# A GRU layer with a routed feed-forward on one core: the first expert weights arrive in four parts and are split inside the recurrence

## The chip, the cores and the metric

The kernel runs on 1 core of a Trainium2 chip. The metric is the device time of one execution in microseconds (us). Engines are written PE (TensorE), DVE (VectorE), ACT (ScalarE), POOL (GpSimd) and SP (SyncE); SP issues most of the transfers here, POOL issues those with an address per row.

## The reference

Two sublayers, each added to its input. The second sends every token to one of 8 experts.

```python
# x: (16, 256, 128) f32, so 4096 tokens of 128; W (384, 128); gate_w (8, 128); w1 (8, 128, 512); w2 (8, 512, 128)
gates = einsum('bsd,hd->bsh', layernorm(x), W)          # forget, input, hidden
...                                                      # log-space form of
h_t = F_t * h_(t-1) + (1 - F_t) * g(hidden_t)            # along the 256 steps of a sequence
x = x + h
tokens = layernorm(x)
expert = argmax(tokens @ gate_w.T)                       # one of 8
out = gelu(tokens @ w1[expert]) @ w2[expert]             # every token by its own expert
x = x + out
```

(The line on h_t is the recurrence that the reference's cumulative log sums amount to.) All inputs and the output are float32.

## The kernel before

**Phase 1, the recurrence.** The 4096 tokens are 32 tiles of 128, in 8 blocks of 4 tiles (512 tokens, two sequences). Everything is written out by hand for each engine, with semaphores between engines; each engine runs its own list in order. The loop `for p in STEPS` takes two blocks a step, a = 2p and b = 2p + 1, and finishes the two blocks of the step before. There are 4 such steps and a fifth that only finishes. In step p ACT runs `sigmoids(a)`, `sigmoid_x(a)`, `normalise(a + 2)` (four activations), `sigmoids(b)`, `sigmoid_x(b)`, `turned(a + 2)`, `normalise(b + 2)`, a load of the table for logarithms, `logs(a)`, `logs(b)`, `turned(b + 2)` (lines 285 to 334). DVE runs `candidate(a)` and `candidate(b)`, between and around them the scans, the residuals and the routing of the blocks before, and at the end of the step `smaller` and `difference` of a and b (lines 457 to 484). In step 0 DVE takes the statistics of blocks 4 to 7 before the first `smaller` (line 480). `smaller(a)` reads what `logs(a)` wrote; the first gate product of the next step on PE (line 562) needs `smaller(a)`, so a step cannot begin before the last one's `smaller(a)`.

**Routing.** After the blocks of a unit (2 blocks, the last two units 1 block each), `choose` and `send` on DVE write `place`, the row of a DRAM buffer for each token. POOL then issues one scatter per tile (line 247, `rows_by_expert<-row,place`), 32 in all. After the last unit DVE computes a chain of tiny vectors (lines 490 to 507): where each expert's region ends (`fill_at`, signalled by `fillers_ready`) and which region each of 39 slots of 128 rows reads (`slot_at`, signalled by `slots_ready`). SP writes 8 fillers of 128 rows (line 195), then waits for `slots_ready`, for all fillers and for all 32 scatters, and only then loads the first rows of the slots (line 202, `xg<-rows_by_expert`).

**The first expert weights.** `w1` (2 MB) is loaded by one transfer after x (line 189), then `w2`. For the first product, w1 is split into two bf16 tensors: `w1h`, its rounded value, on ACT (line 339), and `w1l`, w1 minus w1h, on DVE (line 512). Each is made in four pieces of 128x1024. ACT makes its four after the fifth step of the recurrence, DVE makes its four after the tiny vectors.

**Phase 2, the experts.** For each of 39 slots: statistics and normalisation, a transpose, three bf16 products with w1h and w1l for each quarter (lines 655 to 657), gelu, four products with w2 (line 669), the residual, and a scatter of 128 rows by POOL (line 254). PE waits for `w1l_done` of 4 before the first slot (line 645).

Of the kernel before, what the change touches and what calls it, by code (L numbers as in the profile page):

```python
# [5 lines left out]
def build_gru_and_routed_ffn(nc, x_in, W_in, gate_w_in, w1_in, w2_in, out):  # L6
    f32, bf16, i32 = mybir.dt.float32, mybir.dt.bfloat16, mybir.dt.int32
    ALU, ACT, AX = mybir.AluOpType, mybir.ActivationFunctionType, mybir.AxisListType
# [30 lines left out]
    with ctx:  # L39
# [6 lines left out]
        def sem(name):  # L46
            return ctx.enter_context(nc.semaphore(name))
# [96 lines left out]

        RANKS = 3 * UT * E

        names = """ident_zero ident_done before_one pool_consts dve_consts W_loaded gw_loaded w1_loaded
        w2_loaded gw_steps gw_centred WT_ready WT_sb stats aggr ve_done negm_done rstd_done norm xT_ready xT_sb
        fi_done gx_done lgx_done sig_done sx_done ln_done low_done nd_done F_done g_done v_done scan_done hT_ready
        lgh_done x2_done route onehot ranks_used run_done rank_ready place_done w1h_done w1l_done  # L150
# [1 line left out]
        xh_done xl_done up_done gelu_done down_done y_done rows_scattered""".split()  # L152
        s = {n: sem(n) for n in names}
        x_loaded = [sem(f"x_loaded{b}") for b in range(NB)]
        rows_loaded = [sem(f"rows_loaded{g}") for g in range(NG)]
        scattered = [sem(f"scattered{k}") for k in range(RING)]

# [18 lines left out]
        @block.sync  # L176
        def _(sp):
            def places(at):

                return nc.values_load_multi_w_load_instructions(  # L180
                    at, engines=[mybir.EngineType.SP], min_val=0, max_val=E * REGION - P,
                    skip_runtime_bounds_check_because="counts of T tokens, kept below the last region's end by VectorE")[1]

            sp.dma_start(x[:, 0:BT, :], x_tiles[:, 0:BT, :]).then_inc(x_loaded[0], 16)
            sp.dma_start(W_nat[:], W_in.rearrange("(g p) d -> p g d", p=P)).then_inc(s["W_loaded"], 16)
            sp.dma_start(gw_nat[:], gate_w_in).then_inc(s["gw_loaded"], 16)
            for b in range(1, NB):
                sp.dma_start(x[:, tiles(b), :], x_tiles[:, tiles(b), :]).then_inc(x_loaded[b], 16)
            sp.dma_start(w1[:].rearrange("p (e f) -> p e f", e=E), w1_in.rearrange("e d f -> d e f")).then_inc(s["w1_loaded"], 16)
            sp.dma_start(w2[:].rearrange("p (e c d) -> p e c d", e=E, c=FC),  # L190
                         w2_in.rearrange("e (c p) d -> p e c d", p=P)).then_inc(s["w2_loaded"], 16)

            sp.wait_ge(s["fillers_ready"], 1)
            for e, at in enumerate(places(fill_at[0:1, :])):
                sp.dma_start(rows[bass.ds(at, P), :], filler[:]).then_inc(s["fillers_stored"], 16)
            sp.wait_ge(s["slots_ready"], 1)
            next_rows = places(slot_at[0:1, 0:GROUP])
            sp.wait_ge(s["fillers_stored"], 16 * E)
            sp.wait_ge(s["rows_scattered"], 16 * NT)
            for g in range(NG):  # L200
                for m, at in enumerate(next_rows):
                    sp.dma_start(xg[g * GROUP + m][:], rows[bass.ds(at, P), :]).then_inc(rows_loaded[g], 16)
                if g + 1 < NG:
                    next_rows = places(slot_at[0:1, (g + 1) * GROUP:(g + 2) * GROUP])
# [62 lines left out]
        @block.scalar  # L267
        def _(act):
            act.preload_act_table_set("sigmoid_and_others")

            def normalise(b):
                wait(act, "rstd_done", 2 * b + 2)
                wait(act, "xT_ready", b - 1)
                for t in range(BT):
                    n = b * BT + t
                    ins = act.activation(xn[:, b % 2, t], x[:, n], ACT.Identity, bias=shift[:, n:n + 1], scale=rstd[:, n:n + 1])  # L276
                ins.then_inc(s["norm"], 1)

            def turned(b):
                wait(act, "xT_ready", b + 1)  # L280
                wait(act, "lgx_done", b - 1)
                wait(act, "gx_done", b - 1)
                act.activation(xnT[:, b % 2], T2[:], ACT.Copy).then_inc(s["xT_sb"], 1)

            def sigmoids(b):
                wait(act, "fi_done", b + 1)
                act.activation(sig[:, b % 2], FI[b % 2][:], ACT.Sigmoid).then_inc(s["sig_done"], 1)  # L287

            def sigmoid_x(b):
                wait(act, "gx_done", b + 1)  # L290
                wait(act, "g_done", b - 1)
                act.activation(sx[:, b % 2], GX[:], ACT.Sigmoid).then_inc(s["sx_done"], 1)  # L292

            def forget(b):
                wait(act, "nd_done", b + 1)
                wait(act, "scan_done", b - 1)
                act.activation(keep[:, b % 2], nd[:, b % 2], ACT.Sigmoid).then_inc(s["F_done"], 1)

            def logs(b):
                wait(act, "sig_done", b + 1)  # L300
                act.activation(sig[:, b % 2], sig[:, b % 2], ACT.Ln, bias=tiny[:, 0:1]).then_inc(s["ln_done"], 1)

            act.wait_ge(s["WT_ready"], 1)
            act.activation(WT[:].rearrange("p g h -> p (g h)"), T1[:, 0:3 * H], ACT.Copy)
            act.activation(gwT[:], T1[:, 3 * H:3 * H + E], ACT.Copy).then_inc(s["WT_sb"], 1)
            act.wait_ge(s["dve_consts"], 1)
            normalise(0)
            normalise(1)
            turned(0)
            turned(1)  # L310

            for p in STEPS:
                a, b = 2 * p, 2 * p + 1
                if p > 0:
                    act.preload_act_table_set("sigmoid_and_others")
                    forget(a - 2)
                if p < NP:
                    sigmoids(a)
                if p > 0:
                    forget(b - 2)  # L320
                if p < NP:
                    sigmoid_x(a)
                    if p + 1 < NP:
                        normalise(a + 2)
                    sigmoids(b)
                    sigmoid_x(b)
                    if p + 1 < NP:
                        turned(a + 2)
                        normalise(b + 2)
                    act.preload_act_table_set("natural_log_exp_and_others")  # L330
                    logs(a)
                    logs(b)
                    if p + 1 < NP:
                        turned(b + 2)

            act.wait_ge(s["w1_loaded"], 16)
            for c in range(4):
                c4 = slice(c * E * F // 4, (c + 1) * E * F // 4)
                act.activation(w1h[:, c4], w1[:, c4], ACT.Copy).then_inc(s["w1h_done"], 1)
            act.preload_act_table_set("gelu_and_others")  # L340

            for n in FFN_STEPS:
                if is_slot(n):
                    wait(act, "up_done", n + 1)
                    wait(act, "down_done", n - 2)
                    act.activation(hid[:, n % 3], PU[n % 3], ACT.Gelu).then_inc(s["gelu_done"], 1)  # L346
                if is_slot(m := n + 2):
                    wait(act, "xg_turned", m + 1)
                    wait(act, "up_done", m - 2)
                    act.activation(xh[:, m % 3], PX[m % 2], ACT.Copy).then_inc(s["xh_done"], 1)  # L350
# [3 lines left out]
        def _(dve):  # L354
# [26 lines left out]
            def difference(b):  # L381
                wait(dve, "low_done", b + 1)
                dve.tensor_tensor(nd[:, b % 2], sig[:, b % 2, 0], sig[:, b % 2, 1], ALU.subtract).then_inc(s["nd_done"], 1)

            def candidate(b):
                wait(dve, "sx_done", b + 1)
# [70 lines left out]
            for p in STEPS:  # L457
# [4 lines left out]
                    values(b - 2)  # L462
                if p < NP:
                    candidate(a)
                if p > 0:
                    recurrence(b - 2)
                    residual(a - 2)
                    if p == NP:
                        choose(NU - 2)
                        send(NU - 2)  # L470
                if p < NP:
                    candidate(b)
                if p > 0:
                    residual(b - 2)
                    choose(p - 1 if p < NP else NU - 1)
                    send(p - 1 if p < NP else NU - 1)
# [28 lines left out]
            after(dve.scalar_tensor_tensor(at_f[:], in_e[:], float(P), e_row[:], ALU.mult, ALU.add))  # L505

            dve.tensor_scalar(slot_at[:], at_f[:], fill_f[0:1, E - 1:E], None, ALU.min).then_inc(s["slots_ready"], 1)

            for c in range(4):
                c4 = slice(c * E * F // 4, (c + 1) * E * F // 4)  # L510
                dve.wait_ge(s["w1h_done"], c + 1)
                dve.tensor_tensor(w1l[:, c4], w1[:, c4], w1h[:, c4], ALU.subtract).then_inc(s["w1l_done"], 1)


            for n in FFN_STEPS:
                if is_slot(m := n - 3):
# [182 lines left out]
```

## Time and profile before

| | |
|---|---|
| median of 3 runs | 197.29 us (194.66, 197.29, 197.36) |
| the profiled execution | 195.01 us, its span 193.0 us |
| PE busy | 134.5 us (70%) |
| PE weight loads | 108.2 us (56%) |
| DVE busy | 110.0 us (57%) |
| ACT busy | 89.6 us (46%) |
| POOL busy | 104.6 us (54%) |
| mean granted PE clock | 0.824 of full speed |

The span is what the profiler recorded; the run's time holds 2.0 us around it. No engine is busy all the time, because the two phases have different limits. The shares say little about a change that only moves work; the rows further down are of single places in time, with the start of an instruction or a group, its length, and in brackets how long its engine had idled and what ended that.

### The profile page before, as it was taken

The numbers are of one execution on the slowest core, as the hardware profiler recorded it, in microseconds if no ns is written. First come the engines' busy times: TensorE is split into PE (matmuls) and PEld (weight loads), VectorE is DVE, ScalarE is ACT, GpSimd is POOL, SyncE is SP. The second block draws the span as 40 slices with busy tenths as digits, with TensorE's granted clock in tenths as the row PEclk, the third lists the DMA queues.
The fourth block names the chain that finished last, engine by engine and source line by source line (L and its number), as shares of the span: only waits on it lengthen the run. The fifth ranks groups of instructions, "written<-read, shape, count | busy, mean of one in ns | idle before, by whom it ended". The sixth has DMA issues, their size and how long they took to land. (4 is left out here: it accounts for less than half of the span.)

```text
span 193.0 us, 3921 instructions
## 1 busy us (share of the span) xinstructions
PE 134.5 (70%) x1124; PEld 108.2 (56%) x1124; DVE 110.0 (57%) x397; ACT 89.6 (46%) x166; POOL 104.6 (54%) x146
## 2 busy tenths in 40 slices
PE   7659519975992994056100189999999999999900
PEld 2235304852581473055000088999999999999900
DVE  0901399668748965995891465565564556544200
ACT  2365794789659647591000044434434443443200
POOL 4570084006742860677783242777777777786630
PEclk9988975995897599555555559999999999999985
DMA  4999800000110110011140332444301011111000
GB/s 127 299 357 331 233 0 5 0 2 27 41 41 0 55 58 0 27 43 55 64 128 27 90 79 69 129 116 111 82 30 42 19 46 41 37 41 57 3 0 0
DMA packets 15778, 14.05 MB, mean 73 GB/s; under 512 B 2172, under 2 KB 12679, under 8 KB 15760
## 3 DMA queue, kind: packets, MB, share of 16 engines
q1 hardware_dynamic: 13488, 9.60, 17.9%
q0 software_dynamic: 2272, 4.22, 6.7%
q8 instruction: 10, 0.16, 0.3%
q14 instruction: 8, 0.07, 0.1%
HBM read 9.07 MB, written 5.20 MB: 74 GB/s over the span
## 5 line engine op out<-in xcount | busy, mean ns | idle before, releaser
L247 POOL DMA_INDIRECT rows_by_expert<-row,place x32 | 37.4, 1168 | 34.1 <-DVE place L445 25.3
L254 POOL DMA_INDIRECT out_dram<-yo,xg x39 | 38.6, 989 | 12.4 <-issue 9.6
L346 ACT ACTIVATE hid<-FI 128x512 f32<-128x512 f32 x39 | 23.3, 598 | 40.1 <-PE FI L657 39.1
L655 PE MATMUL FI<-xh,w1h 128*128 128x128 bf16 x156 | 31.4, 227 | 0.7 <-DVE xl L537 0.6
L656 PE MATMUL FI<-xl,w1h 128*128 128x128 bf16 x156 | 31.0, 224 | 0.0
L657 PE MATMUL FI<-xh,w1l 128*128 128x128 bf16 x156 | 31.0, 224 | 0.0
L562 PE MATMUL FI<-xnT,WT 128*128 128x512 f32 x32 | 22.3, 836 | 8.7 <-DVE sig L379 8.7
L537 DVE TENSOR_TENSOR xl<-T,xh 128x128 bf16<-128x128 f32 x39 | 11.4, 291 | 29.2 <-ACT xh L350 29.0
L661 PE MATMUL T<-ident,xn 128*128 128x128 f32 x39 | 11.3, 294 | 16.8 <-DVE xn L524 16.8
L350 ACT ACTIVATE xh<-T 128x128 bf16<-128x128 f32 x39 | 10.5, 271 | 23.3 <-PE T L661 23.3
L655 PEld LDWEIGHTS FI<-xh,w1h 128*128 x156 | 15.7, 100 | 4.0 <-issue 1.7
L656 PEld LDWEIGHTS FI<-xl,w1h 128*128 x156 | 15.8, 101 | 0.4
L562 PEld LDWEIGHTS FI<-xnT,WT 128*128 128x128 f32 x32 | 7.5, 259 | 15.1 <-issue 10.9
L524 DVE TENSOR_SCALAR xn<-xg,mv,rstd 128x128 f32<-128x128 f32 x39 | 14.5, 373 | 2.1 <-POOL rstd L262 2.1
L657 PEld LDWEIGHTS FI<-xh,w1l 128*128 x156 | 15.7, 100 | 0.0
L661 PEld LDWEIGHTS T<-ident,xn 128*128 128x128 f32 x39 | 5.8, 148 | 16.8 <-issue 16.8
L388 DVE SCALAR_TENSOR_TENSOR cand<-GX,sx 128x512 f32<-128x512 f32 x8 | 5.5, 688 | 16.7 <-ACT sx L292 16.7
L669 PE MATMUL GX<-w,hid 128*128 x104 | 14.4, 282 | 0.0
L669 PE MATMUL FI<-w,hid 128*128 x104 | 13.8, 276 | 0.0
L669 PE MATMUL R<-w,hid 128*128 x104 | 13.8, 276 | 0.0
L287 ACT ACTIVATE sig<-FI 128x1024 f32<-128x1024 f32 x8 | 8.2, 1024 | 10.8 <-PE FI L562 10.7
L276 ACT ACTIVATE xn<-x,shift,rstd 128x128 f32<-128x128 f32 x32 | 13.1, 487 | 0.0
(110 smaller groups left out, 284.8 us busy)
## 6 DMA issues: line engine op xcount, KB each, us to landing
xg<-rows_by_expert SPq DMA_DIRECT2D x39, 64.5 KB, 1.9
x<-in_L_attn_x_t_dram SPq DMA_DIRECT2D x8, 256.0 KB, 4.9
w<-in_L_ffn_w_dram SPq DMA_DIRECT2D x1, 2048.0 KB, 9.8
out_dram<-yo,xg POOLq DMA_INDIRECT x39, 2.2
rows_by_expert<-filler SPq DMA_DIRECT2D x8, 64.5 KB, 3.3
rows_by_expert<-row,place POOLq DMA_INDIRECT x32, 2.4
W_nat<-in_L_attn_W_dram SPq DMA_DIRECT2D x1, 192.0 KB, 3.1
gw_nat<-in_L_ffn_gate_w_dram SPq DMA_DIRECT2D x1, 4.0 KB
```

What stands on the lines that cost most here:

```text
L247: pool.indirect_dma_start(rows, bass.IndirectOffsetOnAxis(place[:, t:t + 1], 0), row[:, t, :], None, bounds_check=last_row, oob_is_err=Fal ...
L254: pool.indirect_dma_start(out_rows, bass.IndirectOffsetOnAxis(xg[n - 4][:, D:D + 1].bitcast(i32), 0), yo[r][:], None, bounds_check=last_to ...
L276: ins = act.activation(xn[:, b % 2, t], x[:, n], ACT.Identity, bias=shift[:, n:n + 1], scale=rstd[:, n:n + 1])
L346: act.activation(hid[:, n % 3], PU[n % 3], ACT.Gelu).then_inc(s["gelu_done"], 1)
L524: dve.tensor_scalar(xn2[:, m % 3], xg[m][:, 0:D], mv2[:, m, 0:1], rstd2[:, m:m + 1], ALU.subtract, ALU.mult).then_inc(s["norm2"], 1)
L537: dve.tensor_tensor(xl[:, m % 3], PX[m % 2], xh[:, m % 3], ALU.subtract).then_inc(s["xl_done"], 1)
L562: ins = pe.matmul(FI[b % 2][:, k], WT[:, k], xnT[:, b % 2], start=True, stop=True)
L655: pe.matmul(o, hi, xh[:, n % 3], start=True, stop=False)
L656: pe.matmul(o, hi, xl[:, n % 3], start=False, stop=False)
L657: ins = pe.matmul(o, lo, xh[:, n % 3], start=False, stop=True)
L661: pe.transpose(PX[m % 2], xn2[:, m % 3], ident[:]).then_inc(s["xg_turned"], 1)
L669: ins = pe.matmul(PY[m % 3], hid[:, m % 3, c * P:(c + 1) * P], w2[:, bass.ds(w + c * D, D)], start=(c == 0), stop=(c == FC - 1))
```

## The change

The single transfer of w1 becomes four, of two experts each, at the same place in SP's list, each with a semaphore of its own. The four pieces of `w1h` are made on ACT in steps 0 and 1 of the recurrence, one after `normalise(a + 2)` and one after `sigmoid_x(b)`. The four pieces of `w1l` are made on DVE in the same steps: piece 0 after `candidate(a)` of step 0, piece 1 after `candidate(b)` of step 0, piece 2 before and piece 3 after `candidate(b)` of step 1. Sizes and forms of the instructions stay as they were, and each piece of w1l waits for its piece of w1h.

```diff
+        w1_loaded = [sem(f"w1_loaded{c}") for c in range(4)]
...
-            sp.dma_start(w1[:].rearrange("p (e f) -> p e f", e=E), w1_in.rearrange("e d f -> d e f")).then_inc(s["w1_loaded"], 16)
+            w1_parts = w1[:].rearrange("p (e f) -> p e f", e=E)
+            for c in range(4):
+                e2 = slice(c * E // 4, (c + 1) * E // 4)
+                sp.dma_start(w1_parts[:, e2], w1_in[e2].rearrange("e d f -> d e f")).then_inc(w1_loaded[c], 16)
...
+            def high_half(c):
+                c4 = slice(c * E * F // 4, (c + 1) * E * F // 4)
+                act.wait_ge(w1_loaded[c], 16)
+                act.activation(w1h[:, c4], w1[:, c4], ACT.Copy).then_inc(s["w1h_done"], 1)
...
                     sigmoid_x(a)
                     if p + 1 < NP:
                         normalise(a + 2)
+                    if p < 2:
+                        high_half(2 * p)
                     sigmoids(b)
                     sigmoid_x(b)
+                    if p < 2:
+                        high_half(2 * p + 1)
...
-            act.wait_ge(s["w1_loaded"], 16)
-            for c in range(4):
-                c4 = slice(c * E * F // 4, (c + 1) * E * F // 4)
-                act.activation(w1h[:, c4], w1[:, c4], ACT.Copy).then_inc(s["w1h_done"], 1)
...
+            def low_half(c):
+                c4 = slice(c * E * F // 4, (c + 1) * E * F // 4)
+                dve.wait_ge(s["w1h_done"], c + 1)
+                dve.tensor_tensor(w1l[:, c4], w1[:, c4], w1h[:, c4], ALU.subtract).then_inc(s["w1l_done"], 1)
...
                     candidate(a)
+                    if p == 0:
+                        low_half(0)
...
+                    if p == 1:
+                        low_half(2)
                     candidate(b)
+                    if p < 2:
+                        low_half(2 * p + 1)
...
-            for c in range(4):
-                c4 = slice(c * E * F // 4, (c + 1) * E * F // 4)
-                dve.wait_ge(s["w1h_done"], c + 1)
-                dve.tensor_tensor(w1l[:, c4], w1[:, c4], w1h[:, c4], ALU.subtract).then_inc(s["w1l_done"], 1)
```

ACT's list in step 0, from `sigmoid_x(0)` to `turned(3)`, before the change (`sx` is written by `sigmoid_x`, `xn` by `normalise`, `xnT` by `turned`, `sig<-FI` by `sigmoids`, `sig<-sig,tiny` by `logs`):

```order
L292 ACTIVATE sx<-GX 128x512
L276 ACTIVATE xn<-x,shift,rstd 128x128 x4
L287 ACTIVATE sig<-FI 128x1024
L292 ACTIVATE sx<-GX 128x512
L283 ACTIVATE xnT<-T 128x512
L276 ACTIVATE xn<-x,shift,rstd 128x128 x4
L330 ACT_TABLE_LOAD
L301 ACTIVATE sig<-sig,tiny 128x1024 x2
L283 ACTIVATE xnT<-T 128x512
```

The same place in the changed kernel:

```order
L296 ACTIVATE sx<-GX 128x512
L280 ACTIVATE xn<-x,shift,rstd 128x128 x4
L319 ACTIVATE w1h<-w 128x1024
L291 ACTIVATE sig<-FI 128x1024
L296 ACTIVATE sx<-GX 128x512
L319 ACTIVATE w1h<-w 128x1024
L287 ACTIVATE xnT<-T 128x512
L280 ACTIVATE xn<-x,shift,rstd 128x128 x4
L343 ACT_TABLE_LOAD
L305 ACTIVATE sig<-sig,tiny 128x1024 x2
L287 ACTIVATE xnT<-T 128x512
```

Two activations of 128x1024 stand ahead of the logarithms now. Step 1 has the same two insertions.

DVE's list in step 1, from the scan of block 1 to the first row of `choose(0)`, before the change (`cand` is written by `candidate`, `row` by `residual`):

```order
L402 SCALAR_TENSOR_TENSOR h<-keep,val 128x256 x2
L407 TENSOR_TENSOR row<-x,T 128x4x128
L388 SCALAR_TENSOR_TENSOR cand<-GX,sx 128x512
L407 TENSOR_TENSOR row<-x,T 128x4x128
L425 TENSOR_TENSOR lg_h<-R,rstd 128x64
```

In the changed kernel:

```order
L416 SCALAR_TENSOR_TENSOR h<-keep,val 128x256 x2
L421 TENSOR_TENSOR row<-x,T 128x4x128
L397 TENSOR_TENSOR w1l<-w,w1h 128x1024
L402 SCALAR_TENSOR_TENSOR cand<-GX,sx 128x512
L397 TENSOR_TENSOR w1l<-w,w1h 128x1024
L421 TENSOR_TENSOR row<-x,T 128x4x128
L439 TENSOR_TENSOR lg_h<-R,rstd 128x64
```

One subtraction stands on each side of `candidate(3)` now, and the second is ahead of the residual of block 1 and of the routing of unit 0.

## Rows read from the trace of the kernel before

**Rows 1.** Busy time by stretch: us, PE, PEld, DVE, ACT, POOL, granted clock, DMA share, GB/s.

```profile
120.00:130.00 10.00, 10.00 (x122) 9.54 (x121) 5.77 (x30) 4.22 (x12) 7.47 (x10) 1.00 0.42 112
```

**Rows 2.** Timeline of DVE between the phases: start, length, instruction, count, idle before.

```profile
97.56 4.61 DVE L512 TENSOR_TENSOR w1l<-w,w1h 128x1024 bf16<-128x1024 f32 x4
107.62 0.68 DVE L532 BATCH_NORM_STATS2 st<-xg 128x6 f32<-128x128 f32 x3 [5.45 <-DMA xg<-rows_by_expert]
```

**Rows 3.** Timeline of ACT between the phases.

```profile
82.46 3.88 ACT L339 ACTIVATE w1h<-w 128x1024 bf16<-128x1024 f32 x4
...
110.90 0.49 ACT L350 ACTIVATE xh<-T 128x128 bf16<-128x128 f32 x2 [23.26 <-PE T L661]
```

**Rows 4.** Timeline of POOL: scatters of the last three units.

```profile
78.44 0.97 POOL L247 DMA_INDIRECT rows_by_expert<-row,place  x1 [6.82 <-DVE place L445]
...
83.72 1.51 POOL L247 DMA_INDIRECT rows_by_expert<-row,place  x1 [0.30 <-issue]
...
97.03 0.98 POOL L247 DMA_INDIRECT rows_by_expert<-row,place  x1 [0.30 <-issue]
98.31 4.72 POOL L247 DMA_INDIRECT rows_by_expert<-row,place  x1 [0.30 <-issue]
```

**Rows 5.** Timeline of DVE beside the scatter of 83.72.

```profile
83.71 0.67 DVE L394 SCALAR_TENSOR_TENSOR val<-keep,cand 128x512 f32<-128x512 f32 x1
```

**Rows 6.** Timeline of SP: the fillers' issues and the first load of rows.

```profile
95.42 4.01 SPq L195 DMA_DIRECT2D rows_by_expert<-filler  x8
104.69 7.18 SPq L202 DMA_DIRECT2D xg<-rows_by_expert  x10
```

**Rows 7.** Line 247, the scatter issued at 98.31: issue to landing.

```profile
DMA to landing us min/median/max: 6.2/6.2/6.2
```

**Rows 8.** Line 247, the scatter issued at 97.03.

```profile
DMA to landing us min/median/max: 4.9/4.9/4.9
```

**Rows 9.** Line 195, the last filler, issued at 99.10.

```profile
DMA to landing us min/median/max: 3.5/3.5/3.5
```

**Rows 10.** Line 195, all eight fillers.

```profile
DMA to landing us min/median/max: 2.0/3.3/3.6
```

**Rows 11.** Timeline of ACT in step 0 of the recurrence.

```profile
17.95 1.64 ACT L276 ACTIVATE xn<-x,shift,rstd 128x128 f32<-128x128 f32 x4
20.02 1.02 ACT L287 ACTIVATE sig<-FI 128x1024 f32<-128x1024 f32 x1 [0.43 <-PE FI L562]
21.77 0.60 ACT L292 ACTIVATE sx<-GX 128x512 f32<-128x512 f32 x1 [0.73 <-PE GX L567]
22.27 0.59 ACT L283 ACTIVATE xnT<-T 128x512 f32<-128x512 f32 x1
```

**Rows 12.** Timeline of DVE in step 0.

```profile
22.41 0.69 DVE L388 SCALAR_TENSOR_TENSOR cand<-GX,sx 128x512 f32<-128x512 f32 x1 [3.61 <-ACT sx L292]
23.01 0.86 DVE L369 BATCH_NORM_STATS2 st<-x 128x6 f32<-128x128 f32 x4
...
27.72 1.19 DVE L379 TENSOR_TENSOR sig<-sig,FI 128x1024 f32<-128x1024 f32 x1
```

**Rows 13.** Timeline of PE: the first gate products of step 1.

```profile
29.05 3.75 PE L562 MATMUL FI<-xnT,WT 128*128 128x512 f32 x4 [3.96 <-DVE sig L379]
```

**Rows 14.** Timeline of ACT in step 1.

```profile
39.53 0.60 ACT L292 ACTIVATE sx<-GX 128x512 f32<-128x512 f32 x1 [2.01 <-PE GX L567]
```

**Rows 15.** Timeline of DVE in step 1.

```profile
40.16 0.69 DVE L388 SCALAR_TENSOR_TENSOR cand<-GX,sx 128x512 f32<-128x512 f32 x1 [1.70 <-ACT sx L292]
40.77 0.68 DVE L407 TENSOR_TENSOR row<-x,T 128x512 f32<-128x512 f32 x1
...
44.63 1.22 DVE L379 TENSOR_TENSOR sig<-sig,FI 128x1024 f32<-128x1024 f32 x1 [0.46 <-ACT sig L301]
```

**Rows 16.** Line 189, the single transfer of w1, issued at 7.07.

```profile
DMA to landing us min/median/max: 9.8/9.8/9.8
```

**Rows 17.** Line 190, the transfer of w2, issued at 8.13.

```profile
DMA to landing us min/median/max: 15.8/15.8/15.8
```

More of the change, by code:

```diff
@@ L145, in build_gru_and_routed_ffn @@
         RANKS = 3 * UT * E
-        names = """ident_zero ident_done before_one pool_consts dve_consts W_loaded gw_loaded w1_loaded
+        names = """ident_zero ident_done before_one pool_consts dve_consts W_loaded gw_loaded
         w2_loaded gw_steps gw_centred WT_ready WT_sb stats aggr ve_done negm_done rstd_done norm xT_ready xT_sb
```

## The prediction

> **What bounds the kernel now.** I read the busy time by stretch first. In phase 2 PE is busy for 10.00 of every 10.00 us at full granted clock [rows 1], and nothing in the change touches that phase, so the question is when it starts. The timelines around the gap between the phases come next. DVE's four pieces of w1l run from 97.56 to 102.17, and DVE then still idles for 5.45 us until the first rows have landed, at 107.62 [rows 2]. ACT's four pieces of w1h end at 86.34 and ACT has no work until 110.90 [rows 3]. So neither group is itself what phase 2 waits for. What it waits for is SP's first load of rows, at 104.69 [rows 6], and SP waits there for all scatters and all fillers. The last scatter is the late one: POOL issues it at 98.31, it takes 4.72 us where the one before took 0.98 [rows 4], and it lands 6.2 us after its start, at 104.5 [rows 7], 0.2 us before SP goes on.
>
> Why 4.72? It starts while w1l runs and ends 0.86 us after w1l has ended (103.03 against 102.17). The scatter of 83.72 does the same on a small scale: it starts 0.01 us after a DVE operation on two SBUF tensors, which ends at 84.38, and ends at 85.23, 0.85 us after it, with 1.51 us where others need 0.97 [rows 4, 5]. I read it so: a scatter that starts beside such an operation waits for its end and then takes its usual time. The four w1l follow each other without a gap (4 x 1.15 = 4.61), so the scatter gets in only behind the last.
>
> Before that, POOL is the path. It waits 6.82 us for the places of unit 2, starts at 78.44 and then issues 16 scatters one after the other up to 98.31 [rows 4]. Whatever delays the recurrence delays 78.44, and all behind it, by as much. Within the recurrence the chain from one step to the next passes through `smaller(a)`: PE idles 3.96 us for it before the first products of step 1 [rows 13].
>
> **The change, part by part.**
>
> *Four transfers for one.* SP issues three more, all before it has anything else to do until 95.42 [rows 6]. The single transfer landed at 7.07 + 9.8 = 16.9 [rows 16]. A quarter should not land later than the whole, and x, queued before, is not moved. The first piece of w1h is wanted at 17.95 + 1.64 = 19.6 [rows 11]. I cost this at nothing. If the cover of 2.7 us is gone, ACT stands still with `sigmoids(1)` behind it (a rival below). w2 may land a little later than 23.9 [rows 17], against a need after 110.
>
> *Step 0.* A piece of w1h costs 3.88 / 4 = 0.97 us [rows 3], a piece of w1l 4.61 / 4 = 1.15 [rows 2]. Piece 0 on ACT starts at 19.6 and pushes `sigmoids(1)` from 20.02 to 20.6. That is absorbed, for `sigmoid_x(1)` waited 0.73 us more for PE [rows 11]. Piece 0 on DVE runs from 20.6 to 21.8, inside DVE's 3.61 us of idle time that ends at 22.41 [rows 12]. It is free. Piece 1 is not. On ACT it starts at 22.27, where `turned(2)` stood [rows 11], and ends at 23.2. DVE waits for it with the statistics of four blocks queued behind: piece 1 of w1l ends at 24.4, and the statistics start then and not at 23.01 [rows 12], 1.4 us late. They run without a gap up to `smaller(0)` at 27.72 [rows 12], so `smaller(0)` comes at 29.1. ACT's logarithms are only 0.97 late and were ready before. **Step 0: +1.4.**
>
> *Step 1.* Piece 2 on ACT delays `sigmoids(3)` by up to 0.97, but `sigmoid_x(3)` had idled 2.01 us for PE [rows 14]. Piece 2 on DVE needs 1.15 of the 1.70 us before `candidate(3)` [rows 15]. Free both. Piece 3 on ACT starts when `sigmoid_x(3)` ends (40.1 in the old times) and ends at 41.1; all the rest of ACT's step is 0.97 late. On DVE piece 3 ends at 42.2, and the residual at 40.77 and the routing of unit 0 come 1.4 to 1.5 us late. `smaller(2)` had idled 0.46 us for the logarithms [rows 15], so it comes later by the larger of 0.97 (ACT) and 1.45 - 0.46 = 0.99 (DVE). **Step 1: +1.0.** The scatters of unit 0 are late too, but POOL idled 6.82 us before unit 2 [rows 4]. Sum for the recurrence: **+2.4**. Bounds: if only ACT's part counted, 2 x 0.97 = 1.9; if the whole pair did both times, 2 x (0.97 + 1.15) = 4.2.
>
> *The end of phase 1.* The w1h pieces free ACT where it was idle: 0. The w1l pieces free DVE where it was idle too, but also the last scatter. With 0.97 instead of 4.72 us it could land at 104.5 - 3.75 = 100.8 in old times. Then something else is last: the last filler, issued at 99.10, landed 3.5 us later, at 102.6 [rows 9], and that had nothing to do with DVE's list as far as I see. Also, the scatter of 97.03, not slowed on POOL, landed after 4.9 us [rows 4, 8], so among the fillers a scatter lands late. By that row the last scatter lands at 98.31 + 4.9 = 103.2. I take 103.2, the nearest row in time and kind: 104.5 - 103.2 = **-1.3**. Bounds: 0 if the scatter stays as slow; at most 104.5 - (99.10 + 2.0) = -3.4, with fillers as quick as their fastest [rows 10].
>
> Here a page bears on it. The Trainium skill, SBUF — State Buffer, section "Who interferes with whom", says that a `tensor_tensor` with both inputs in SBUF contends only with GpSimd's reads, and that it did not stall descriptor generation in their probe. By that page the gain would be 0 and the sum +2.4. The trace speaks against it: the two scatters end 0.86 and 0.85 us behind the end of such operations. No sum hangs on it.
>
> **Sum:** +2.4 - 1.3 = **+1.1 us**. The profiled execution would go from 195.01 to 196.1; it lies 2.3 below the median of the runs. On the median it is 197.29 + 1.1 = **198.4 us**.
>
> **The rivals.**
>
> A. *More comes back at the end.* If the last filler and scatter landed late only because of w1l, the gain is up to 3.4, the net +2.4 - 3.4 = -1.0: 196.3. For: both late landings, 4.9 and 3.5, fall beside w1l. Against: the fillers are issued by SP, and nothing of DVE's stands between their issue and their landing. Chance 0.20.
>
> B. *The last scatter is slow from another cause*, the eight fillers that SP issues from 95.42 to 99.43 [rows 6]. Then it stays slow, nothing comes back, and the net is +2.4: 199.7. Against: the scatter of 97.03 began among the fillers and took 0.98 on POOL [rows 4]. Chance 0.08, the page's rule counted in it.
>
> C. *Slower by over 2%: the weights come late.* Four transfers might share the engines with w2 and with each other. If the first part landed only with w2, at 23.9 [rows 17], ACT would wait 4.3 us from 19.6, with `sigmoids(1)`, `sigmoid_x(1)` and `turned(2)` behind it, and step 0 would be late by about 4.3 + 1.4 = 5.7. The net is 5.7 + 1.0 - 1.3 = +5.4: 202.7. It decides when part 0 lands after 19.6, and costs its lateness one for one. Against: the whole of w1 was there at 16.9 with w2 queued behind it. Chance 0.06.
>
> D. *The recurrence absorbs the pieces.* PE's idle 3.96 us is no slack, since it ends with `smaller`; I see none, but the shift could be only ACT's 1.9 or less. The net is +0.5 or below, under 197.8. Chance 0.08.
>
> My forecast, between +0.5 and +2.2, has 0.50, and 0.08 is left for what none of these covers.
>
> **The numbers.** A measurement tells about 2% from no change here, 3.9 us. Forecast, A, B and D all lie within that, C beyond. Of the 0.08 outside them I give half to a gain over 3.9 us, for which no row has the source, and half to a recurrence that loses the whole 4.2 or a little more. So faster 0.04, same 0.86, slower 0.10. The range must hold A and B, and the runs of one kernel already lie 2.7 us apart: from 194.66 with no change, 194.6, to 197.36 + 2.4 and another 0.8 for a costlier step, 200.6.
>
> **What would show it.** Right: the last scatter takes about 0.97 us on POOL and SP's first load stands 0.2 us behind the last landing, with the last scatter or filler landing 4 to 5 us after the scatter's start; POOL's wait for unit 2 ends near 80.9; the first products of step 1 start near 30.5; ACT never waits for weights. The forecast is wrong if `sigmoids(1)` follows a wait on a transfer (C), if the last scatter is still over 4 us (B), if its landing takes 2.4 us (A), or if POOL starts unit 2 before 80 or after 82.

## The result: 1.0% slower, and the profile after

The changed kernel takes 196.73 us (median of 20 runs, 194.41 to 199.43), the kernel before 195.29 (median of 20, 192.82 to 197.36). The ratio is 1.0095, 95% interval [1.0063, 1.0127], so +1.9 us (1.2 to 2.5). The medians are of all runs, while the ratio compares only runs in the faster of the two states that a kernel's executions fall into. The ratio is clear of 1 and within 2%. The forecast was +1.1 us, and no change by over 2%.

The tail of phase 1 on POOL in the changed kernel, with its first and its last scatter of the last three units, in place of [rows 4]:

```profile
82.28 0.97 POOL L251 DMA_INDIRECT rows_by_expert<-row,place  x1 [7.22 <-DVE place L459]
...
87.56 1.51 POOL L251 DMA_INDIRECT rows_by_expert<-row,place  x1 [0.31 <-issue]
...
100.86 0.99 POOL L251 DMA_INDIRECT rows_by_expert<-row,place  x1 [0.30 <-issue]
102.16 0.97 POOL L251 DMA_INDIRECT rows_by_expert<-row,place  x1 [0.30 <-issue]
```

The last scatter takes 0.97 us and not 4.72. The unit starts 3.84 us later than in [rows 4]. SP's fillers and first load, for [rows 6]:

```profile
99.28 4.01 SPq L199 DMA_DIRECT2D rows_by_expert<-filler  x8
107.02 4.88 SPq L206 DMA_DIRECT2D xg<-rows_by_expert  x7
```

The load comes 2.33 us later (104.69 before). So of 3.84 us some 1.5 came back at the end. DVE in steps 0 and 1, for [rows 12, 15]:

```profile
20.76 1.22 DVE L397 TENSOR_TENSOR w1l<-w,w1h 128x1024 bf16<-128x1024 f32 x1 [1.79 <-ACT w1h L319]
22.64 0.69 DVE L402 SCALAR_TENSOR_TENSOR cand<-GX,sx 128x512 f32<-128x512 f32 x1 [0.66 <-ACT sx L296]
23.58 1.23 DVE L397 TENSOR_TENSOR w1l<-w,w1h 128x1024 bf16<-128x1024 f32 x1 [0.26 <-ACT w1h L319]
24.73 0.86 DVE L378 BATCH_NORM_STATS2 st<-x 128x6 f32<-128x128 f32 x4
...
29.43 1.19 DVE L388 TENSOR_TENSOR sig<-sig,FI 128x1024 f32<-128x1024 f32 x1
...
39.72 1.22 DVE L397 TENSOR_TENSOR w1l<-w,w1h 128x1024 bf16<-128x1024 f32 x1
41.50 0.69 DVE L402 SCALAR_TENSOR_TENSOR cand<-GX,sx 128x512 f32<-128x512 f32 x1 [0.56 <-ACT sx L296]
42.44 1.23 DVE L397 TENSOR_TENSOR w1l<-w,w1h 128x1024 bf16<-128x1024 f32 x1 [0.25 <-ACT w1h L319]
```

Pieces 0 and 2 end before the `candidate` behind them could start (DVE still idles 0.66 and 0.56 us). Piece 1 holds the statistics back, and `smaller(0)` (29.43) is 1.7 us later; 0.2 of it lay ahead of the pieces already, for ACT's `normalise(2)` starts at 18.14 here and at 17.95 in [rows 11]. On ACT the first piece of w1h starts as soon as `normalise(2)` is done, with no wait for weights:

```profile
18.14 1.64 ACT L280 ACTIVATE xn<-x,shift,rstd 128x128 f32<-128x128 f32 x4
19.68 1.04 ACT L319 ACTIVATE w1h<-w 128x1024 bf16<-128x1024 f32 x1
...
40.87 0.60 ACT L296 ACTIVATE sx<-GX 128x512 f32<-128x512 f32 x1 [1.09 <-PE GX L581]
```

What the prediction did not have stands in the granted clock. Busy time by stretch, first the kernel before, step 2 (columns as in [rows 1], the granted clock is the third from the end):

```profile
43.50:50.00 6.50, 4.16 (x11) 1.92 (x9) 5.83 (x10) 4.75 (x6) 4.59 (x4) 0.50 0.09 31
50.50:60.00 9.50, 8.32 (x55) 6.32 (x53) 5.78 (x14) 7.31 (x15) 4.47 (x4) 1.00 0.10 35
```

and the changed kernel, step 2:

```profile
44.50:54.00 9.50, 7.31 (x23) 3.75 (x23) 7.96 (x18) 7.51 (x9) 5.41 (x5) 0.50 0.08 28
54.50:64.50 10.00, 8.08 (x60) 6.18 (x60) 6.16 (x17) 7.09 (x13) 3.29 (x3) 1.00 0.08 26
```

PE goes down to its lower level (0.50, 1.2 GHz) once around each change of step, among its waits for `xn`, the routing and `smaller`, and the low stretch runs on into the new step. It lasted 6.8 us in each of the steps 1 to 3 of the kernel before, and in the changed one 6.8 in steps 1 and 3 and 10.2 in step 2. In step 2 it goes on under the third gate product and the logits, as PE's rows show:

```profile
48.34 3.75 PE L576 MATMUL FI<-xnT,WT 128*128 128x512 f32 x4 [1.79 <-DVE sig L388]
51.88 1.91 PE L581 MATMUL GX<-xnT,WT 128*128 128x512 f32 x2
53.59 1.39 PE L586 MATMUL R<-gwT,xnT 128*128 128x8 f32 x8
```

The second and the third group took 1.31 and 0.95 us in step 2 before.

Step 3 has its share too, with a stretch as long as before that lies later. The first 10 us from `smaller(4)`, before and changed:

```profile
61.64:71.64 10.00, 8.63 (x31) 4.97 (x32) 8.08 (x11) 6.45 (x8) 7.85 (x8) 0.72 0.15 48
64.98:74.98 10.00, 8.64 (x26) 4.62 (x27) 8.17 (x11) 6.13 (x8) 7.87 (x8) 0.67 0.15 48
```

A granted clock of 0.72 over 10 us is 5.6 us at the lower level, 0.67 is 6.6 us. In step 3 `GX` took 1.34 us before and takes 1.86 now.

### The profile page after: what moved, and what is told of

Read it like the earlier page. It is cut to its first block and busy times, and to the rows that moved or that the text cites. A ratio compares the mean times of both kernels' runs of the same rounds, so it can differ in the third digit from the quotient of the medians.

```text
span 195.6 us, 3924 instructions
## 1 busy us (share of the span) xinstructions
PE 136.8 (70%) x1124; PEld 109.6 (56%) x1124; DVE 110.5 (57%) x397; ACT 89.5 (46%) x166; POOL 100.6 (51%) x146
## 5 line engine op out<-in xcount | busy, mean ns | idle before, releaser
L251 POOL DMA_INDIRECT rows_by_expert<-row,place x32 | 33.4, 1043 | 36.5 <-DVE place L459 27.7
L546 DVE BATCH_NORM_STATS2 st<-xg 128x6 f32<-128x128 f32 x39 | 8.8, 280 | 8.7 <-DMA xg<-rows_by_expert 8.7
L683 PEld LDWEIGHTS FI<-w,hid 128*128 128x128 f32 x104 | 13.1, 198 | 0.0
## 6 DMA issues: line engine op xcount, KB each, us to landing
xg<-rows_by_expert SPq DMA_DIRECT2D x39, 64.5 KB, 1.9
rows_by_expert<-filler SPq DMA_DIRECT2D x8, 64.5 KB, 3.5
```

Source lines behind the costliest of these rows:

```text
L251: pool.indirect_dma_start(rows, bass.IndirectOffsetOnAxis(place[:, t:t + 1], 0), row[:, t, :], None, bounds_check=last_row, oob_is_err=Fal ...
L683: ins = pe.matmul(PY[m % 3], hid[:, m % 3, c * P:(c + 1) * P], w2[:, bass.ds(w + c * D, D)], start=(c == 0), stop=(c == FC - 1))
```

## The experiments

Times of whole kernels spread by 2.4% between executions (192.8 to 197.4 for the kernel before), so the ratios below settle about 1 us at best. The traces settle tenths where the low stretches agree. For them I use five marks: the starts of `smaller(0)`, `smaller(2)`, `smaller(4)`, `smaller(6)` on DVE and, at the end, the distance from the last scatter's start to SP's first load.

**Second traces of both kernels** (no edit).

> The kernel before, unchanged, for a second trace of it. In the first trace the distances of smaller(0), smaller(2), smaller(4), smaller(6) on DVE were 16.9, 17.0, 16.4 us. If the changed kernel's longer steps 2 and 3 (18.0 and 16.9) come from how long PE's clock stays at its lower level in an execution and not from the change, such distances vary between traces of one kernel by some tenths up to 1 us.

> The changed kernel, unchanged, for a second trace of it. Theory 1: smaller(0) at 29.1 to 30.0 and smaller(2) about 2.4 us later than before as in the first trace, but the steps 2 and 3 need not be 18.0 and 16.9 us again; with 17.0 and 16.4 POOL starts unit 2 near 80.8 and the span is near 194. Rival (the change itself makes those steps longer): they are 18.0 and 16.9 again, and POOL starts unit 2 at 82.3.

| trace | smaller(0) | (2) | (4) | (6) | last scatter | SP's load | distance |
|---|---|---|---|---|---|---|---|
| before | 27.72 | 44.63 | 61.64 | 78.08 | 98.31 | 104.69 | 6.38 |
| before, second | 27.74 | 44.92 | 62.06 | 78.56 | 98.56 | 105.06 | 6.50 |
| changed | 29.43 | 46.98 | 64.98 | 81.92 | 102.16 | 107.02 | 4.86 |
| changed, second | 29.27 | 46.75 | 64.71 | 81.64 | 101.88 | 107.08 | 5.20 |

The marks repeat within 0.5 us, the lower level's 10.2 us in step 2 too. I had thought that steps 2 and 3 of the changed kernel could be 17.0 and 16.4 us in a second trace; the rival held, they were 17.96 and 16.93 again. In means the change adds 1.6, 0.5, 0.9 and 0.5 us in the stretches up to `smaller(0)`, (2), (4) and (6), and another 0.1 up to the last scatter: 3.6. The distance falls by 1.4. SP's load is 2.2 later, which agrees with the timed 1.9.

**w1l a second time at the end.**

```diff
+            for c in range(4):          # behind slot_at, in the changed kernel
+                c4 = slice(c * E * F // 4, (c + 1) * E * F // 4)
+                dve.tensor_tensor(w1l[:, c4], w1[:, c4], w1h[:, c4], ALU.subtract).then_inc(s["w1l_done"], 1)
```

> The changed kernel, and besides, DVE computes the four pieces of w1l a second time at their old place behind slot_at (PE waits for both). Theory 1 (a scatter that starts beside an operation on two SBUF tensors waits for its end): the last scatter takes 4.7 us on POOL again, lands 6.2 us after its start, and SP's first load comes 1.5 us later against the last scatter's start than in the changed kernel; total 1.5 us over the changed kernel, about 1.018 of the kernel before. Rival (the last scatter is slow by the fillers, or nothing comes back): the last scatter takes 0.97 us and the total equals the changed kernel, about 1.0095.

Ratio 1.0110 [1.0060, 1.0161], too wide to place against 1.0095, and below the 1.018 that I expected. On the scatter the trace is clear:

```profile
99.77 4.61 DVE L531 TENSOR_TENSOR w1l<-w,w1h 128x1024 bf16<-128x1024 f32 x4
...
100.52 4.72 POOL L251 DMA_INDIRECT rows_by_expert<-row,place  x1 [0.30 <-issue]
...
106.98 4.89 SPq L206 DMA_DIRECT2D xg<-rows_by_expert  x7
```

The scatter is slow again, it ends 0.86 us behind w1l as before (105.24 against 104.38), and the distance is back at 6.46 us. So w1l on DVE beside it is what makes the scatter slow. The total did not follow, because the recurrence was shorter: SP's load stands at 106.98, no later than in the changed kernel. The low stretches were 6.8, 6.8 and 3.4 us here, and steps 2 and 3 took 16.4 and 16.2 us from the recurrence code that took 18.0 and 16.9 in the changed kernel.

**A gap between the pieces at the end.**

```diff
                 dve.wait_ge(s["w1h_done"], c + 1)
+                wait(dve, "w1l_done", c)      # in the kernel before
```

> The kernel before, with one wait added: each piece of w1l at the end waits until the piece before it is complete. Theory 1: DVE leaves a gap between the pieces, the last scatter gets in at the end of the first piece it meets and takes 0.9 to 2.0 us instead of 4.7; SP's first load comes about 1.0 to 1.5 us earlier; ratio to before 0.992 to 0.995. If POOL needs a longer gap than such a wait leaves, the last scatter stays at 4.7 and the ratio is 1.000. Rival (fillers slow the scatter): 4.7 and 1.000.

```profile
97.63 5.19 DVE L513 TENSOR_TENSOR w1l<-w,w1h 128x1024 bf16<-128x1024 f32 x4
98.27 1.42 POOL L247 DMA_INDIRECT rows_by_expert<-row,place  x1 [0.30 <-issue]
103.93 0.92 SPq L202 DMA_DIRECT2D xg<-rows_by_expert  x2
```

The four pieces take 0.58 us more, and the scatter gets in behind the first, ending 0.85 us after it: 1.42 us. The distance is 5.66, 0.8 shorter where I expected 1.0 to 1.5. Ratio 0.9962 [0.9918, 1.0006]: in the direction expected and a little smaller (0.992 to 0.995), and its interval just reaches 1. The wait for the end of a piece is shown; that the whole kernel is faster by it is not.

**Without w1l.**

```diff
+            dve.memset(w1l[:], 0.0).then_inc(s["w1l_done"], 4)     # at DVE's start
...
-            for c in range(4):          # the four subtractions behind slot_at
```

> The kernel before, but w1l is not computed: it is set to 0 at the start, which leaves out the low part of w1 in the first product, and PE still does all its products. It shows the end's gain alone, with nothing added to the recurrence. Theory 1: the last scatter takes 0.97 us, SP's first load comes 1.3 to 1.6 us earlier (103.1 to 103.4 in the old times), ratio 0.992 to 0.994. If the fillers' late landing was also caused by w1l, the gain is up to 3.4 us and the ratio 0.983. Rival (fillers slow the scatter): 1.000.

```profile
98.60 0.97 POOL L247 DMA_INDIRECT rows_by_expert<-row,place  x1 [0.30 <-issue]
...
104.11 8.12 SPq L202 DMA_DIRECT2D xg<-rows_by_expert  x11
```

The distance is 5.51: with nothing of w1l near it the end gives back 0.9 to 1.0 us in this trace, 1.2 to 1.6 in the two of the changed kernel; I expected 1.3 to 1.6. Over all runs the distance is 6.35 to 6.50 in the four traces with unbroken w1l work beside the last scatter, and 4.75 to 5.56 in the eight with none beside it and all fillers on SP. The 3.75 us that POOL saves do not come back in full. The last scatter landed 5.2 us after its start here, 4.5 and 4.9 in the changed kernel, as [rows 8] had it, and not 2.3. Ratio 0.9961 [0.9913, 1.0008], so by time the end's gain alone is not told from none.

**Four fillers by ACT**, in the kernel of the next experiment.

```diff
+            for at in fill_on_act:      # fill_at of experts 4 to 7, after fillers_ready
+                act.dma_start(rows[bass.ds(at, P), :], filler[:]).then_inc(s["fillers_stored"], 16)
```

> The kernel with one piece per step at the free places, and besides, four of the eight fillers are issued by ACT beside SP's four. With w1l gone from the end, theory 1 has the last filler and the queue of writes as what SP's first load waits for (5.6 us after the last scatter's start with that kernel, 4.9 with the changed one). If issuing the fillers is what counts, they are all issued 2 us earlier and the load comes 1 to 2 us earlier, ratio about 0.982. If the writes themselves are what takes the time (they land one after the other, about 0.6 us each), nothing is gained: ratio as that kernel's, about 0.990.

I expected 1 to 2 us if issuing counts and nothing if the writes do. All fillers were issued within 1.95 us, by SP and ACT at once, and took up to 5.4 us to land instead of 4.6. The last scatter landed after 4.5, the distance was 4.73 against 5.56 without this. Ratio 0.9931 [0.9881, 0.9981] against 0.9895 [0.9826, 0.9963], not told apart. Issuing them earlier gave at most 0.8 us; most of it was lost in the landing. What holds the writes to DRAM is left open.

**Only w1h early.**

```diff
-                    if p == 0:
-                        low_half(0)
...
-                    if p == 1:
-                        low_half(2)
                     candidate(b)
-                    if p < 2:
-                        low_half(2 * p + 1)
...
+            for c in range(4):
+                low_half(c)                     # behind slot_at again
```

> The changed kernel, but the four pieces of w1l are made at their old place at the end; only w1h is early. Theory 1: ACT's list alone is 0.97 us late behind pieces 1 and 3; in step 0 smaller(0) was ready by ACT before DVE reached it (absorbed, 0 to 0.1), in step 1 smaller(2) waits for the logarithms (+1.0), and nothing comes back at the end, the last scatter takes 4.7 us: +1.0 us, ratio 1.005. Rival (ACT carries the whole cost of the recurrence): +2.4 us, ratio 1.012.

`smaller(0)` at 27.79, nothing lost (before: 27.72). `smaller(2)` at 45.85, 0.9 to 1.2 later, waiting for ACT's logarithms. Then step 2 took 16.62 us against 17.0 to 17.1 before, so that the rest is 0.3 to 0.8 later; the low stretch ended 4.7 us after `smaller(2)` here, and 5.5 to 5.8 before. The scatter took 4.83 us. Ratio 0.9999 [0.9962, 1.0036], where I expected 1.005, just outside. So in step 0 the loss is DVE's queue, not ACT's, and an ACT delay of 0.97 us in step 1 does cost about 1 us there.

**Only step 0 as in the changed kernel**, pieces 2 and 3 at free places of steps 1 and 2.

```diff
-                    if p < 2:
-                        high_half(2 * p + 1)    # after sigmoid_x(b)
+                    if p == 0:
+                        high_half(1)
```

> Pieces 0 and 1 stand where the changed kernel has them in step 0; piece 2 goes to step 1 and piece 3 to step 2, both at the free places after normalise(a + 2) and before candidate(b). So only step 0 has a piece after sigmoid_x(b) and after candidate(b). Theory 1: smaller(0) at 29.1 to 29.5 (+1.5 against before), smaller(2) not later than that by another step term: 46.1 to 46.5 against 46.75 to 47.0 in the changed kernel, POOL's unit 2 at 80.0 to 81.0. If piece 3 of the changed kernel costs nothing, smaller(2) stands at 46.75 to 47.0 here too.

`smaller(0)` at 29.22, as expected. `smaller(2)` at 47.18, later than in the changed kernel and 0.7 beyond what I expected, and POOL's unit 2 at 81.80 and not 80.0 to 81.0. The price of piece 3 can't be read off it directly, because the low stretch of 10.2 us was in step 1 this time: `GX` and the logits there took 1.91 and 1.38 us, and the step 17.96. The run tells something else: the same loss of about 1 us came in a step that has only a piece at a free place, with a shift by step 0 alone.

**One piece per step, at the places that were free.**

```diff
-                    if p < 2:
-                        high_half(2 * p)
+                    high_half(p)        # after normalise(a + 2), steps 0 to 3
                     sigmoids(b)
...
+                    low_half(p)         # before candidate(b), steps 0 to 3
                     candidate(b)
```

All other calls of `high_half` and `low_half` are taken out.

> The changed kernel with the pieces spread over four steps: in step p ACT makes piece p of w1h after normalise(a + 2), DVE makes piece p of w1l before candidate(b); nothing stands after sigmoid_x(b) or after candidate(b). Theory 1: the recurrence is not longer than in the kernel before (POOL starts unit 2 at 78.2 to 78.9 in a trace), the end gives back 1.5 us; ratio to before about 0.992 (0.988 to 0.996). Rival (the recurrence pays for any piece, 0.97 us of ACT per step): +3.9 - 1.5, ratio 1.012.

Ratio 0.9895 [0.9826, 0.9963], from four runs: the interval lies below 1, which the changed kernel's does not, but a gain of 2% is not shown. Its trace shows no gain, for SP's load stands at 105.22. There the whole recurrence lies later from `sigmoids(0)` on by 0.3 us and more, with steps of 17.36, 17.22 and 16.55 us and low stretches of 6.8 us each. POOL starts unit 2 at 80.01, later than I expected (78.2 to 78.9). Part of this is the clock ahead of step 1: PE's low stretch in step 0 ran up to 17.7 and not 16.0 as before. From the transposes behind it (22.38, before 21.57) to `smaller(0)` it is 6.14 us against 6.15, so piece 0 costs nothing. For the other places the next pair shows it with the clock up.

**PE kept busy where it waits for `smaller`.**

```diff
+                if p + 1 < NP:
+                    wait(pe, "g_done", b + 1)
+                    keep_warm(GX, 15 if p == 0 else 9)
```

> The changed kernel, and besides, PE does throwaway products (128x512 bf16 into the bank of GX, which is free then) at the end of steps 0, 1 and 2, 15, 9 and 9 of them, where it idles before smaller. Theory 2 (the part of the loss beyond my sum is the lower clock level, 6.8 us a step in the kernel before and 10.2 us in step 2 of the changed one, which follows on PE's idle time): the low stretches get shorter or go, the first products of a step take 2.0 instead of 3.6 to 3.8 us, steps take 15.3 to 16.3 us from smaller to smaller instead of 18.0 and 16.9; ratio to before 0.98 to 1.00. Rival (the longer steps come from the order of the work, not from the clock): steps as long as before, ratio 1.0095 or above.

> The same throwaway products in the kernel with one piece per step at the free places. Theory 2: both gains add, the steps take 15.3 to 16.3 us instead of 17.1, the end gives back 1.4 us; ratio 0.96 to 0.98. Rival: as that kernel without them, about 0.990.

| | ratio to before | smaller(0) | step 1 | step 2 | step 3 | low stretch in steps 1 to 3 |
|---|---|---|---|---|---|---|
| changed + products | 0.9805 [0.9744, 0.9867] | 29.53 | 15.93 | 16.35 | 14.49 | 3.4 us (44.5 to 47.9), into step 2 |
| free places + products | 0.9607 [0.9546, 0.9669] | 27.70 | 14.93 | 14.96 | 14.49 | none |

In both the next low stretch begins about 1 us before `smaller(6)`. Both ratios lie in the range expected; the steps of the second kernel are shorter than the 15.3 to 16.3 us that I expected.

In the second of these kernels, step 1 on PE:

```profile
24.91 3.40 PE L555 MATMUL GX<-ones 128*128 128x512 bf16 x15
29.03 1.95 PE L568 MATMUL FI<-xnT,WT 128*128 128x512 f32 x4 [0.72 <-DVE sig L385]
30.82 1.02 PE L573 MATMUL GX<-xnT,WT 128*128 128x512 f32 x2
```

With the throwaway products ahead of it the first four matmuls take 1.95 us and not 3.75 as in [rows 13], at a granted clock of 1.00:

```profile
27.50:34.00 6.50, 5.78 (x22) 3.04 (x21) 6.40 (x13) 5.74 (x10) 3.67 (x9) 1.00 0.02 4
```

Each step is some 2 us shorter. This is also the clean comparison of the two placements. `smaller(0)` at 27.70 equals before, so piece 0 is free there. With piece 1 it is at 29.53, 1.8 us later, of which 0.35 lay ahead of both (the transposes before it start at 21.91 against 21.56), so that piece 1 costs 1.5. In step 1, which both kernels run at the upper level (the changed one up to its last 1.0 us), pieces 2 and 3 cost 15.93 - 14.93 = 1.0 us and one piece at the free place of step 2 leaves the step at 14.96, as long as step 1. Step 3 takes 14.49 in both, with a piece of each in it and without: the free place is free. And the changed kernel falls to the lower level at the end of step 1 even with the products, while the other does not. PE had waited 1.98 us for `xn` shortly before, and 1.03 us in the other; that this wait is the reason is not shown. The 1.4 us that its step 2 is longer came through the throwaway products themselves: the nine took 3.57 us at the lower level against 2.10, and the first gate product started 2.83 us after `smaller(2)` against 1.36.

**More throwaway products**, 24 after step 3 and 36 ahead of phase 2.

```diff
-                if p + 1 < NP:
+                if p < NP:
                     wait(pe, "g_done", b + 1)
-                    keep_warm(GX, 15 if p == 0 else 9)
+                    keep_warm(GX, (15, 9, 9, 24)[p])
...
             pe.wait_ge(s["w1l_done"], 4)
+            keep_warm(GX, 36)
```

> The kernel with one piece per step at the free places and throwaway products at the end of steps 0 to 2, and more of them: 24 at the end of step 3, and 36 ahead of the first slot of phase 2, where PE idles 15 us and the first products ran at the lower level (128x128 products 0.31 us apart by 0.11 against 0.05 later). Theory 2: the clock is at its upper level from about the middle of the 36 on, phase 2 starts at full clock and is shorter by 2 to 2.5 us; the logits of the last two blocks take 0.96 instead of 1.71 us, which moves the fillers about 1.5 us earlier but the scatters, one after the other on POOL, hold the end of that stretch; ratio 0.94 to 0.95. Rival (the products delay the first slot, being still under way at the lower level when the rows are there): the start of phase 2 is 1 to 2 us later and the ratio 0.96 or more.

Ratio 0.9629 [0.9573, 0.9684], no better than 0.9607. Neither account had it. Of the logits of the last two blocks, the first group took 0.96 us as expected and the second 1.72, as before. Ahead of phase 2:

```profile
91.57 9.83 PE L555 MATMUL GX<-ones 128*128 128x512 bf16 x36 [4.18 <-DVE slot_at L519]
103.38 0.58 PE L671 MATMUL T<-ident,xn 128*128 128x128 f32 x2 [1.98 <-DVE xn L530]
...
105.83 0.31 PE L665 MATMUL FI<-xh,w1h 128*128 128x128 bf16 x1
```

The granted clock had risen (1.00 from 95.5 to 105.6), PE idled in that time for 1.98 us and, behind the transposes, for 0.79, and from 105.75 to 109.0 it is 0.50 again: the products of the second slot take 0.31 us each. PE was free before the rows came, but the clock did not stay up. SP's first load was also 0.8 us later than in the trace without the 36 products (97.68 against 96.85), half of it because the last scatter started later.

## Why the prediction came out right, and what it missed

*What bounds the kernel* held. w1h and w1l were not waited for, SP's load behind the last scatter and the fillers was, and the delay of the recurrence went through POOL's start of unit 2 to the end (3.5 us at `smaller(6)` in means, 3.6 at the last scatter). [rows 1] shows only ten microseconds of phase 2: its first products ran at the lower level, 0.31 us each up to 115.0.

*Four transfers for one*: 0, as predicted. Part 0 landed at 13.0 and ACT took it up at 19.68; the last part landed at 17.1, 0.2 later than the whole had. ACT never waited for them, so the rival of late weights (C) fell.

*Step 0: +1.4* measured 1.6 in means. From the transposes at 21.6 to 22.4 to `smaller(0)` it is 6.14 to 6.15 us without piece 1 and 7.62 to 7.63 with it, whatever the clock did before, so the piece cost 1.5. The mechanism, statistics behind piece 1, was right.

*Step 1: +1.0* measured 0.5 in the traces of the two kernels, but 1.0 with the clock at its upper level in both. PE begins step 1 later by 1.7 us and meets less of the low stretch: its first two groups took 3.57 and 1.02 us against 3.75 and 1.25, and `sigmoid_x(3)` was only 1.3 us later.

*The end: -1.3* measured -1.4. The late landing among the fillers, from [rows 8], was the right row. Rival A (up to -3.4) and rival B (0) both fell, B by the second w1l at the end. The net of rival D was 1.9 - 1.3 = +0.6, not +0.5; it fell too, with a recurrence 3.5 us later.

The scatter's issue took 4.72 us beside w1l, 0.97 without, 4.72 with w1l put back. With this fell, for these scatters, what the prediction took from the Trainium skill, SBUF — State Buffer, section "Who interferes with whom": that a `tensor_tensor` does not stall descriptor generation. The other half of the sentence, that such an operation contends with GpSimd's reads, leaves room for what was measured, since the scatter takes its rows' places from SBUF; no run here separates the two.

*The step that failed* is the sum for the recurrence, +2.4. I took every row of the trace as a fixed length and shifted it. It was 3.5, for steps 2 and 3 grew by 0.9 and 0.5 us though nothing stands in them. In step 2 PE's low stretch was 10.2 us instead of 6.8, in both traces of the changed kernel; in step 3 it was as long as before but lay later. Over the first 10 us from `smaller` on, the granted clock in steps 1, 2 and 3 was 0.73, 0.73, 0.72 before and 0.77, 0.62, 0.67 in the changed kernel, which is 5.4, 5.4, 5.6 and 4.6, 7.6, 6.6 us at the lower level. Where it is longer the step is longer by about half of the difference: step 2 by 1.0 us for 2.2, step 3 by 0.5 for 1.0. By the same half, step 1 got back 0.4, which hid part of the 1.0 that pieces 2 and 3 cost.

The other runs fit. The run with the shift of step 0 alone had 0.63 in step 1 and took 17.96 us there, the changed kernel's recurrence with 0.79 and 0.83 in steps 2 and 3 took 16.4 and 16.2, and with PE kept busy step 3 was 14.49 in both placements. So the clock as the source is shown; why a given shift gives 6.8 or 10.2 us (or 3.4, as in one run) is not, and I could not have forecast it from the trace of before.

*How much of the hit is skill.* The terms for the pieces and for the end were right within 0.2 us each, and the term of about +1.0 for the clock was missing. The ratio stayed small because the end's gain took back 1.4 of 3.5 us. Of my own signs, POOL's start of unit 2 "after 82" came true in the first trace (82.28) and was just reached in the second (82.00). And the 198.4 us stood on a median of three runs that was 2.0 above the median of twenty.

## What to carry to other kernels

Work that nobody waits for may still block another engine: look at each long instruction for what else runs at that time, and above all at POOL's scatters beside DVE operations on two SBUF tensors. When idle time of an engine is filled, put each piece right before an instruction that waits for somebody else, not behind it: four of the eight pieces cost 2.5 us in two steps, behind `sigmoid_x(b)` and `candidate(b)`, and the other places cost nothing where the clock was the same. A shift of one or two microseconds changed what clock PE was granted in the steps after, so an estimate by fixed rows was off by 0.4 to 1.0 us per step here; filling PE's wait was worth more here (ratio 0.9607 with the free places) than anything else that was moved.

## What the runs showed of the hardware that was not expected

- A scatter's issue on POOL that started while DVE worked on two SBUF tensors ended 0.85 to 0.86 us after that DVE operation in the three cases worked out above, and 0.97 us is its usual length. In the trace of before the scatters of 46.02, 51.57, 65.23 and 79.72 do the same (0.84 to 0.86). The scatter of 46.02 ended 0.84 us after `difference(2)`, while `smaller(3)`, one of whose inputs is in PSUM, ran on beside it and did not hold it. Four operations in a row with no gap held it 4.72 us; with a wait between them it got in behind the first (1.42 us).
- A filler's write of 64.5 KB to DRAM landed 2.0 us after its issue at the quickest, and after up to 4.6 when eight are issued in 4 us; issued from two queues in 2 us, up to 5.4.
- PE's granted clock fell to its lower level in the gaps at the end of a step and stayed there for 3.4, 6.8 or 10.2 us. In the kernel before it fell at 43.3, and the waits of PE just ahead of that were 1.03 and 0.33 us, with work between them. Ahead of phase 2 it had risen under throwaway products and was down again at 105.8, after waits of 1.98 and 0.79 us.
- One microsecond more of the lower level behind `smaller` made a step about half a microsecond longer.
